# Edge stage of a graph network: edge indices loaded for one chunk at a time, in every turn

## The chip, the cores and the metric

One Trainium2 chip, one NeuronCore. The metric is the device time of one launch in microseconds (us). The kernel before took 3867.47 us, the median of three runs (3866.09, 3867.47 and 3883.02 us).

## What is computed

Four graph layers over 3,125 nodes of 128 features and 50,000 edges, whose destinations are sorted. The change lies in the edge stage of the first layer, which computes for every edge a message and eight attention scores:

```python
src, dst = (edge_index[0], edge_index[1])
x_src = node_features[src]
h = jax.nn.silu(edge_attr @ fc1 + b1)
h = jax.nn.silu(h @ fc2 + b2)
scale = h @ fc3 + b3
msg = jax.nn.silu(x_src @ W_node * scale + edge_sh @ W_sh)
alpha_in = jnp.concatenate([x_src[:, :SD], node_features[dst, :SD], edge_attr], axis=-1)
a = jax.nn.silu(alpha_in @ aW1 + ab1)
a = jax.nn.silu(a @ aW2 + ab2)
a = a @ aW3 + ab3
```

The products of the node features with `W_node` and with the source part of `aW1` are made once per node ahead of this stage and lie in DRAM as `rows0`, 256 floats a node. The edge stage gathers these rows by `src`. The message is then weighted, summed by destination and used by the rest of the first layer; the other three layers follow and are not touched.

## The kernel before, in words

`edge_messages` (phase `em`) works on 100 chunks of 512 edges (`NC`, `CE`), a chunk being 128 partitions by 4 edges. Each engine runs a loop whose body holds four turns, u = 0 to 3, one for each chunk c = 4i + u (`U` = 4 buffers). The order of work is written out by hand, engine by engine, and held together by semaphores that count named steps (`Steps`); `of(c, "A1")` is the count at which chunk c has passed step A1. Everything below is the branch `fast`, which this graph takes.

- **SP** issues all plain loads and stores in one queue, in program order. `load_indices` (L649) brings `src` and `dst` of two chunks into two of the four slots of `idx`. `load_features` (L654, L655, L657) brings edge features, spherical features and `ends`, the destinations as 16-bit integers repeated on 126 partitions (252 KB for two chunks). Both are issued in odd turns alone, for a pair of chunks p = u // 2: pair p = 0 in turn 1, pair p = 1 in turn 3. `load_table` (L663), `load_window` (L676, two small loads in turns 0 to 2 for a second task, the counting of edges between nodes), `store` (L667, the messages) and `store_window` (L681) fill the rest of the queue. A `value_load` (TENSOR_LOAD) reads a table or window position ahead of the loads that need it. `store(c, u)` waits for ACT's message of chunk c (L863), which ACT writes while the other engines are one or two turns ahead.
- **POOL** does nothing but gather: for each chunk it waits for step TG of chunk c - 4 (DVE L920, the last reader of the buffer `gs`), for the chunk's indices, and issues four indirect DMAs (L742) of 128 rows of 1 KB.
- **PE** per turn: feature products (L764, L765), the spherical product of the chunk before (L757, after step TS, DVE L923), the table product (L771, which needs DVE's `pick`), the gathered rows (L777), then the second half of the chunk before (L786, L792), the next layer (L803, L805), the turning of the scores (L798, which needs DVE's copy L916) and one or two batches of counts (L813).
- **DVE** per turn, in this order: `select` for the next chunk (L911, which needs `ends`), one-hot rows (L960, L961), then `finish` of the chunk before (L916, L917, L920, L923, L926).
- **ACT** per turn: the activations (L849), the message (L863) and a copy of counts (L870).

In what follows p0 and p1 are the two pairs' loads of `ends`: p0 is issued in turn 1 and first needed by the `select` that DVE runs in turn 3; p1 is issued in turn 3 and first needed by the `select` of the turn 1 that follows.

```python
if u % 2:
    sp.wait_ge(early.sem, early.of(c, "A1"))
    load_indices(c + U - 1, u // 2)
    sp.wait_ge(late.sem, late.of(c, "SH"))
    load_features(c + U - 1, u // 2, fast)
store(c, u)
```

Of the kernel before, what the change touches and what calls it, by code (L numbers as in the profile page):

```python
# [558 lines left out]
def edge_messages(k, a_all):  # L559
# [4 lines left out]
    U, NWI, NHI = NCU, NWU, NWU * NH  # L564
# [3 lines left out]
    with k.phase("em") as (sb, sem, block, hop):  # L568
# [9 lines left out]
        idx = sb("idx", [128, U, 8], I32)  # L578
# [7 lines left out]
        h1, h2, a1, a2 = (sb(n, [128, 2, CE]) for n in ("h1", "h2", "a1", "a2"))  # L586
        t1, t2, t3, msg = (sb(n, [128, 2, 4, D]) for n in ("t1", "t2", "t3", "msg"))
        w_in, made = sem("w_in"), sem("made")
        idx_in, feat_in, ends_in = ([sem(f"{n}{p}") for p in range(U // 2)] for n in ("idx_in", "feat_in", "ends_in"))
        tab_in = [sem(f"tab_in{u}") for u in range(U)]  # L590
        msg_out = [sem(f"msg_out{u}") for u in range(2)]
        rows_in = k.rows_in
        early = Steps(sem("early"), ["FC1", "A1", "FC2", "A2"], U)
# [29 lines left out]
        edges = d["sd"][0:EP, :].rearrange("(c p j) s -> c p (j s)", p=128, j=4)  # L623
# [3 lines left out]
        def both(eng, body):  # L627

            with eng.If(eng.value_load(k.fits[0:1, 0:1], min_val=0, max_val=1) == 1):
                body(True)  # L630
            with eng.If(eng.value_load(k.fits[0:1, 0:1], min_val=0, max_val=1) == 0):
                body(False)
# [12 lines left out]

        @block.sync
        def _(sp):
            def load_indices(c, p):
                sp.dma_start(idx[:, 2 * p:2 * p + 2, :], edges[bass.ds(c, 2), :, :].rearrange("c p q -> p c q")).then_inc(idx_in[p], 16)  # L649

            def load_features(c, p, fast):
                both_ = slice(2 * p, 2 * p + 2)
                for at in (0, EA):
                    sp.dma_start(feat[at:at + EA, both_, :], d["ea32"][bass.ds(c, 2), :, :].rearrange("c p q -> p c q")).then_inc(feat_in[p], 16)  # L654
                sp.dma_start(feat[EW_:SHW, both_, :], d["sh16"][bass.ds(c, 2), :, :].rearrange("c p q -> p c q")).then_inc(feat_in[p], 16)  # L655
                if fast:
                    sp.dma_start(ends[:, both_, :].rearrange("p c q -> p (c q)"),  # L657
                                 d["dst16"][bass.ds(c * CE, 2 * CE)].partition_broadcast(BM)).then_inc(ends_in[p], 16)

            def load_table(c, u):  # L660
                at = sp.value_load(k.bases[0:1, bass.ds(c, 1)], min_val=0, max_val=3 * (NP - WN))
                sp.wait_ge(early.sem, early.of(c - U, "A1"))
                sp.dma_start(tab[:, u, :], tabs[bass.ds(at, BM), :]).then_inc(tab_in[u], 16)  # L663

            def store(c, u):
                sp.wait_ge(act_msg.sem, act_msg.of(c, "MSG"))
                sp.dma_start(msgs[bass.ds(c, 1), :, :].rearrange("c p q -> (c p) q"),  # L667
                             msg[:, u % 2, :, :].rearrange("p j f -> p (j f)")).then_inc(msg_out[u % 2], 16)

            def load_window(i, v):  # L670
                w = NWI * i + v
                for h in range(NH):
                    at = sp.value_load(k.starts[0:1, bass.ds(w * NH + h, 1)], min_val=0, max_val=E)
                    if h == 0:
                        sp.wait_ge(keyed.sem, keyed.of(i - 1, "DL"))
                    sp.dma_start(k.sd[:, bass.ds(w, 1), 2 * TH * h:2 * TH * (h + 1)].rearrange("p w c -> p (w c)"),  # L676
                                 d["sd"][bass.ds(at, HS), :].rearrange("(p j) s -> p (j s)", j=TH)).then_inc(sd_in, 16)

            def store_window(i, v):
                sp.wait_ge(adj_ok.sem, adj_ok.of(i * NHI + NH * v + NH - 1, "ADJ"))  # L680
                sp.dma_start(d["adj"][bass.ds(i * NWI + v, 1), :, :].rearrange("w p c -> (w p) c"),  # L681
                             adj[:, v, 0:NB, :].rearrange("p b n -> p (b n)")).then_inc(adj_out[v], 16)

            def body(fast):
                for p in range(U // 2):
                    load_indices(2 * p, p)
                    load_features(2 * p, p, fast)
                if fast:
                    for u in range(U):
                        load_table(u, u)  # L690
                    for v in range(NWI):
                        load_window(0, v)
                with sp.Fori(0, NC // U - 1) as i:
                    for u in range(U):
                        c = U * i + u
                        if fast:
                            if u < NWI:
                                load_window(i + 1, u)
                            load_table(c + U, u)
                        if u % 2:  # L700
                            sp.wait_ge(early.sem, early.of(c, "A1"))
                            load_indices(c + U - 1, u // 2)
                            sp.wait_ge(late.sem, late.of(c, "SH"))
                            load_features(c + U - 1, u // 2, fast)
                        store(c, u)
                        if fast:
                            for v in {1: (0,), 3: (1, 2)}.get(u, ()):
                                store_window(i, v)
                for u in range(U):
                    store(NC - U + u, u)  # L710
                for v in range(NWI if fast else 0):
                    store_window(NC // U - 1, v)
                    sp.wait_ge(adj_out[v], 16 * (NC // U + 1))
                for u in range(2):
                    sp.wait_ge(msg_out[u], 16 * (NC // 2 + 1))

            k.clear_old(sp)
            for to, src in loads:
                sp.dma_start(to, src).then_inc(w_in, 16)
            for s in msg_out + adj_out:  # L720
                sp.sem_inc(s, 16)
            both(sp, body)

        @block.gpsimd
        def _(pool):
            pool.iota(iota_res[:, :], pattern=[[1, 128]], base=0, channel_multiplier=0,
                      allow_small_or_imprecise_dtypes=True).then_inc(made, 1)
            pool.iota(iota_key[:, :], pattern=[[1, 2 * KN]], base=-KEY0, channel_multiplier=0,
                      allow_small_or_imprecise_dtypes=True).then_inc(made, 1)
            pool.iota(base[:, :, :, :], pattern=[[WN, NW], [HN, NH], [0, TH]], base=0, channel_multiplier=0,  # L730
                      allow_small_or_imprecise_dtypes=True).then_inc(made, 1)

            def body(fast):
                with pool.Fori(0, NC // U) as i:
                    for u in range(U):
                        c = U * i + u
                        pool.wait_ge(dve_.sem, dve_.of(c - U, "TG"))
                        pool.sem_inc(hop["pool"], 1)
                        pool.wait_ge(idx_in[u // 2], (i + 1) * 16)
                        pool.sem_inc(hop["pool"], 1)  # L740
                        for j in range(4):
                            pool.indirect_dma_start(out=gs[:, u, j, :], out_offset=None, in_=d["rows0"],  # L742
                                                    in_offset=bass.IndirectOffsetOnAxis(ap=idx[:, u, 2 * j:2 * j + 1], axis=0)
                                                    ).then_inc(rows_in[u], 16)
                            if not fast:
                                pool.indirect_dma_start(out=gd[:, u, j, :], out_offset=None, in_=d["rows0d"],
                                                        in_offset=bass.IndirectOffsetOnAxis(ap=idx[:, u, 2 * j + 1:2 * j + 2], axis=0)
                                                        ).then_inc(rows_in[u], 16)

            both(pool, body)  # L750
# [2995 lines left out]
```

## Time and profile before

| what | us |
|---|---|
| median of the runs | 3867.47 |
| the profiled execution, its own time | 3892.66 |
| its span, first to last instruction | 3890.8 |
| edge stage, first to last message (L863) | 131.7 to 879.5 |
| PE busy in the span | 3408.9 (88%) |
| DVE busy | 1852.3 (48%) |
| ACT busy | 1555.0 (40%) |
| POOL busy | 1796.2 (46%) |

The span is one profiled execution on the one core; the time beside it is what that execution took in all. Matmuls are pipelined and their ends are modelled, so that PE's busy share is an upper figure. In rows of the time line a bracket gives how long the engine was idle before the instruction, and what ended it. SPq is the queue of SP; a DMA's row there lasts as long as its issue, not as its transfer. The profiled execution took 25 us more than the median.

### The profile page before, as it was taken

How to read it: one execution, taken by the hardware profiler on the slowest of the kernel's cores; microseconds unless marked ns; L12 is line 12 of the kernel's file. 1: busy time of each engine (PE TensorE's matmuls, PEld its weight loads, DVE VectorE, ACT ScalarE, POOL GpSimd, SP SyncE). 2: the span in 40 equal slices, each digit the busy share in tenths (PEclk: the TensorE clock that was granted, in tenths of full speed). 3: DMA queues.
4: the chain of work that ended last, by engine and by line, in shares of the span. 5: the costliest groups of instructions: out<-in, count | busy, mean ns of one | idle time of the engine just before them, and what ended most of it. 6: DMA issues, size and time to landing. Idle time of an engine off the chain costs nothing. (4 is left out here: it accounts for less than half of the span.)

```text
span 3890.8 us, 83052 instructions
## 1 busy us (share of the span) xinstructions
PE 3408.9 (88%) x23281; PEld 2110.1 (54%) x23281; DVE 1852.3 (48%) x5399; ACT 1555.0 (40%) x3573; POOL 1796.2 (46%) x1815
## 2 busy tenths in 40 slices
PE   4799999993764999999699999689999979999998
PEld 1566666662542556555455555445555535555554
DVE  6466666665754354444344444334444432353222
ACT  2455555551243454544245454344444331132112
POOL 0555555540034777775577777377777500000000
PEclk8899999996987999999799999899999989999999
DMA  3556656655757455554566666466656444542133
GB/s 104 144 170 174 178 173 180 177 151 127 226 180 213 114 129 128 128 130 104 142 171 178 173 173 179 105 162 159 158 156 158 123 153 174 179 155 107 50 123 124
DMA packets 673822, 586.67 MB, mean 151 GB/s; under 512 B 379103, under 2 KB 527621, under 8 KB 672901
## 3 DMA queue, kind: packets, MB, share of 16 engines
q1 hardware_dynamic: 579886, 377.56, 34.2%
q0 software_dynamic: 77008, 200.24, 19.0%
q10 hardware_dynamic: 16768, 6.91, 0.7%
q8 instruction: 79, 1.29, 0.1%
q14 instruction: 81, 0.66, 0.1%
HBM read 471.65 MB, written 112.79 MB: 150 GB/s over the span
## 5 line engine op out<-in xcount | busy, mean ns | idle before, releaser
L1967 POOL DMA_INDIRECT aw_y<-s_lrows,aw_src x1350 | 1331.8, 986 | 529.5 <-issue 389.2
L2943 PE MATMUL ps<-nl_adj,nl_table 126*128 126x504 bf16 (+1 forms) x3150 | 629.9, 356 | 2.3 <-DVE nl_table L3178 2.3
L742 POOL DMA_INDIRECT em_gs<-s_rows,em_idx x400 | 391.6, 979 | 366.3 <-DMA em_idx<-in_sd 254.1
L1994 PE MATMUL ps<-ident,aw_y 128*128 128x128 f32 x2700 | 409.6, 283 | 121.4 <-DVE aw_y L2330 60.8
L2943 PEld LDWEIGHTS ps<-nl_adj,nl_table 126*128 126x128 bf16 x3150 | 301.2, 96 | 297.6 <-issue 3.0
L2204 ACT ACTIVATE aw_yT<-ps 128x512 f32<-128x512 f32 x675 | 387.6, 596 | 168.5 <-PE ps L1994 166.7
L1994 PEld LDWEIGHTS ps<-ident,aw_y 128*128 128x128 f32 x2700 | 299.0, 142 | 251.1 <-issue 99.0
L2034 PE MATMUL ps<-aw_y,aw_pT 128*63 128x277 f32 x2700 | 367.5, 408 | 1.7 <-ACT aw_pT L2218 1.7
L2365 DVE COPY aw_axd<-ps 128x252 f32<-128x252 f32 x225 | 94.7, 421 | 542.0 <-PE ps L2051 524.4
L2018 PE MATMUL ps<-aw_yT,aw_qt 128*63 128x384 f32 x1800 | 332.7, 492 | 0.5 <-ACT aw_yT L2204 0.5
L2330 DVE TENSOR_TENSOR aw_y<-aw_y 128x768 f32<-128x768 f32 x225 | 213.9, 951 | 187.9 <-DMA aw_y<-s_lrows,aw_src 184.5
L2218 ACT ACTIVATE aw_pT<-ps 128x381 f32<-128x381 f32 x225 | 110.2, 490 | 451.4 <-PE ps L2026 421.6
L2034 PEld LDWEIGHTS ps<-aw_y,aw_pT 128*63 128x63 f32 x2700 | 173.5, 136 | 136.4 <-issue 44.2
L2226 ACT ACTIVATE aw_agr<-ps,aw_inv 127x277 f32<-127x277 f32 x225 | 110.9, 493 | 324.4 <-PE ps L2034 323.9
L849 ACT ACTIVATE em_h<-ps,em_bias 128x512 f32<-128x512 f32 x200 | 137.2, 686 | 172.3 <-PE ps L803 160.4
L849 ACT ACTIVATE em_a<-ps,em_bias 128x512 f32<-128x512 f32 x200 | 137.5, 688 | 117.0 <-PE ps L777 99.0
L961 DVE TENSOR_SCALAR em_oh_key<-em_iota_key,em_key 128x546 bf16<-128x546 int16 x450 | 169.5, 377 | 0.0
L2018 PEld LDWEIGHTS ps<-aw_yT,aw_qt 128*63 128x63 f32 x1800 | 107.3, 137 | 85.1 <-issue 83.0
L2026 PEld LDWEIGHTS ps<-ident,aw_p 127*128 127x128 f32 x675 | 70.7, 142 | 134.2 <-issue 134.2
L2211 ACT ACTIVATE aw_p<-ps,aw_neg 127x384 f32<-127x384 f32 x225 | 131.4, 584 | 8.1 <-DVE aw_neg L2348 2.0
L764 PE MATMUL ps<-em_feat,em_fc 32*128 32x512 f32 x200 | 113.8, 649 | 22.2 <-DMA em_feat<-in_sh 21.2
L813 PE MATMUL ps<-em_oh_key,em_oh_res 128*128 128x273 bf16 x900 | 132.5, 282 | 0.0
(374 smaller groups left out, 5757.4 us busy)
## 6 DMA issues: line engine op xcount, KB each, us to landing
nl_adj<-s_adj SPq DMA_DIRECT2D x20, 3100.8 KB
aw_geoS<-s_geoS SPq DMA_DIRECT2D x450, 94.5 KB
nl_adj<-s_adj SPq DMA_DIRECT2D x15, 2325.6 KB
ws_msg<-s_msg SPq DMA_DIRECT2D x75, 384.0 KB, 3.8
aw_qt<-s_qt SPq DMA_DIRECT2D x225, 126.0 KB
s_msg<-em_msg SPq DMA_DIRECT2D x100, 256.0 KB, 2.9
aw_y<-s_lrows,aw_src POOLq DMA_INDIRECT x1350
s_adj<-em_adj SPq DMA_DIRECT2D x75, 258.4 KB
```

Source lines behind the costliest of these rows:

```text
L742: pool.indirect_dma_start(out=gs[:, u, j, :], out_offset=None, in_=d["rows0"], in_offset=bass.IndirectOffsetOnAxis(ap=idx[:, u, 2 * j:2 * ...
L813: m = nc.tensor.matmul(k.ps[:, ADJ + q, 0:KN], oh_res[:, o, j, :], oh_key[:, o, j, q * KN:(q + 1) * KN], start=j == 0, stop=j == TH - 1)
L849: nc.scalar.activation(to[:, u % 2, :], k.ps[:, bank, :], ACT.Silu, bias=bias[:, col:col + 1]).then_inc(act_.sem, 1)
L961: nc.vector.tensor_scalar(oh_key[:, o, j, :], iota_key[:, :], key[:, v, q:q + 1], None, ALU.is_equal).then_inc(s, 1)
L1967: pool.indirect_dma_start(out=y[:, u, j, 0:W], out_offset=None, in_=table, in_offset=bass.IndirectOffsetOnAxis(ap=src[:, u, j:j + 1], axis ...
L1994: m = nc.tensor.transpose(k.ps[:, FEATURES[n], q * 128:(q + 1) * 128], y[:, u, j, what * D:(what + 1) * D], k.ident[:, :])
L2018: m = nc.tensor.matmul(rows_(v), qt[:, u, v, t, :], yT[:, SLOT[u], t, v * HS:(v + 1) * HS], start=False, stop=t == 1)
L2034: m = nc.tensor.matmul(k.ps[64 * v:64 * v + HW, SUM, 0:SW], pT[:, SLOT[u], j, 64 * v:64 * v + HW], y[:, u, v * TH + j, 0:SW], start=j == 0 ...
L2204: nc.scalar.activation(yT[:, SLOT[u], :, :].rearrange("p t s -> p (t s)")[:, n * 512:(n + 1) * 512], k.ps[:, FEATURES[n], :], ACT.Copy).th ...
L2211: nc.scalar.activation(p[:, SLOT[u], :], k.ps[0:M, SCORE[u], 0:HS], ACT.Exp, bias=neg[:, u:u + 1], scale=SCALE, accum_out=den[:, u:u + 1]) ...
L2330: nc.vector.tensor_tensor(y[:, u, :, D:2 * D], y[:, u, :, W - D:W], bc(y[:, u, :, G0:G0 + 1], [128, T, D]), ALU.mult).then_inc(ready.sem, 1)
L2943: m = nc.tensor.matmul(k.ps[:, bank(i, p), 0:cols * WN], source[:, p, q, b, :], adj[:, a % 2, 0:cols, b * WN:(b + 1) * WN], start=b == 0 a ...
```

## The change

The index load covers one chunk and stands at the head of every turn, ahead of the windows and the table, with its own semaphore for each of the four slots; POOL waits for its chunk's semaphore. The wait for step A1 that protects the slot stands ahead of it. Four loads of 4 KB take the place of two of 8 KB in a round of four turns, and in the prologue.

```diff
-        idx_in, feat_in, ends_in = ([sem(f"{n}{p}") for p in range(U // 2)] for n in ("idx_in", "feat_in", "ends_in"))
+        feat_in, ends_in = ([sem(f"{n}{p}") for p in range(U // 2)] for n in ("feat_in", "ends_in"))
+        idx_in = [sem(f"idx_in{u}") for u in range(U)]
...
-            def load_indices(c, p):
-                sp.dma_start(idx[:, 2 * p:2 * p + 2, :], edges[bass.ds(c, 2), :, :].rearrange("c p q -> p c q")).then_inc(idx_in[p], 16)
+            def load_indices(c, u):
+                sp.dma_start(idx[:, u, :], edges[bass.ds(c, 1), :, :].rearrange("c p q -> (c p) q")).then_inc(idx_in[u], 16)
...
                 for p in range(U // 2):
-                    load_indices(2 * p, p)
+                    for u in range(2 * p, 2 * p + 2):
+                        load_indices(u, u)
                     load_features(2 * p, p, fast)
...
                         c = U * i + u
+                        sp.wait_ge(early.sem, early.of(c, "A1"))
+                        load_indices(c + U, u)
                         if fast:
                             if u < NWI:
                                 load_window(i + 1, u)
                             load_table(c + U, u)
                         if u % 2:
-                            sp.wait_ge(early.sem, early.of(c, "A1"))
-                            load_indices(c + U - 1, u // 2)
                             sp.wait_ge(late.sem, late.of(c, "SH"))
                             load_features(c + U - 1, u // 2, fast)
                         store(c, u)
...
-                        pool.wait_ge(idx_in[u // 2], (i + 1) * 16)
+                        pool.wait_ge(idx_in[u], (i + 1) * 16)
```

SP's queue before, from the start of a round (L693) through turn 1 up to the features of p0; the rows left out are window and table loads with their reads of positions:

```order
L693 ISA
...
L663 DMA em_tab<-s_tab 126x128
L667 ISA [waits em_act_msg]
L667 DMA s_msg<-em_msg 128x512
...
L663 DMA em_tab<-s_tab 126x128
L649 ISA [waits em_early]
L649 DMA em_idx<-in_sd 128x2x8
L703 ISA
L654 ISA [waits em_late]
L654 DMA em_feat<-in_ea 32x2x512 x2
```

The same stretch of SP's queue with the change:

```order
L695 ISA
L650 ISA [waits em_early]
L650 DMA em_idx<-in_sd 128x8
...
L668 ISA [waits em_act_msg]
L668 DMA s_msg<-em_msg 128x512
L698 ISA
L650 ISA [waits em_early]
L650 DMA em_idx<-in_sd 128x8
...
L664 DMA em_tab<-s_tab 126x128
L705 ISA
L655 ISA [waits em_late]
L655 DMA em_feat<-in_ea 32x2x512 x2
```

Turn 0 has gained an index load ahead of its store; in turn 1 the index load has moved from behind the table to the head of the turn, so that between the store of turn 0 and the features of turn 1 there stands one index load as before.

POOL's queue before, one round (each batch of four gathers is one chunk; em_dve counts DVE's steps, TG among them):

```order
L742 DMA em_gs<-s_rows,em_idx 128x256 [waits em_idx_in0]
L742 DMA em_gs<-s_rows,em_idx 128x256 x3
L737 ISA
L742 DMA em_gs<-s_rows,em_idx 128x256 [waits em_dve,em_idx_in0]
...
L742 DMA em_gs<-s_rows,em_idx 128x256 [waits em_dve,em_idx_in1]
```

And with the change:

```order
L744 DMA em_gs<-s_rows,em_idx 128x256 [waits em_idx_in0]
L744 DMA em_gs<-s_rows,em_idx 128x256 x3
L739 ISA
L744 DMA em_gs<-s_rows,em_idx 128x256 [waits em_dve,em_idx_in1]
...
L744 DMA em_gs<-s_rows,em_idx 128x256 [waits em_dve,em_idx_in2]
...
L744 DMA em_gs<-s_rows,em_idx 128x256 [waits em_dve,em_idx_in3]
```

Every chunk's gathers now wait for a load of their own; their number, size and order are the same.

## Rows read from the trace of the kernel before

**Rows 1.** Stretch view of the edge stage: busy us by engine, clock, DMA share, GB/s.

```profile
130.00:880.00 750.00, 729.35 (x5039) 494.05 (x5037) 494.43 (x1723) 409.96 (x643) 376.26 (x384) 0.97 0.60 170
```

**Rows 2.** Waits of POOL and of PE in the stage: total us, times, longest.

```profile
POOL em_gs L742 <- DMA em_idx<-in_sd: 254.1, 49, 12.7
...
PE ps L777 <- DMA em_gs<-s_rows,em_idx: 2.2, 2, 1.3
```

**Rows 3.** Waits of DVE and of PE in the stage, the same columns.

```profile
DVE em_pick L911 <- DMA em_ends<-s_dst: 103.8, 36, 4.3
...
PE ps L798 <- DVE em_a L916: 17.4, 24, 2.2
```

**Rows 4.** Time line of one round around p0: start us, duration, engine, line.

```profile
406.50 0.39 SPq L663 DMA_DIRECT2D em_tab<-s_tab  x1
406.63 0.63 ACT L863 ACTIVATE em_msg<-em_t 128x512 f32<-128x512 f32 x1
...
411.44 0.69 DVE L920 TENSOR_TENSOR em_t<-em_t,em_gs 128x512 f32<-128x512 f32 x1
...
411.99 0.40 SPq L649 DMA_DIRECT2D em_idx<-in_sd  x1
...
412.66 0.82 SPq L654 DMA_DIRECT2D em_feat<-in_ea  x2
...
414.16 0.34 SPq L657 DMA_DIRECT2D em_ends<-s_dst  x1
...
414.53 0.94 POOL L742 DMA_INDIRECT em_gs<-s_rows,em_idx  x1 [5.50 <-DMA em_idx<-in_sd]
...
415.78 0.95 POOL L742 DMA_INDIRECT em_gs<-s_rows,em_idx  x1 [0.30 <-issue]
...
417.89 0.35 DVE L911 TENSOR_SCALAR em_pick<-em_ends,em_node 126x512 bf16<-126x512 int16 x1 [3.56 <-DMA em_ends<-s_dst]
...
419.47 0.28 DVE L916 COPY em_a<-ps 104x128 f32<-104x128 f32 x1
```

**Rows 5.** The same round around p1, turn 3 to turn 1.

```profile
420.38 0.69 DVE L920 TENSOR_TENSOR em_t<-em_t,em_gs 128x512 f32<-128x512 f32 x1
...
426.66 0.69 DVE L920 TENSOR_TENSOR em_t<-em_t,em_gs 128x512 f32<-128x512 f32 x1
...
427.00 0.34 SPq L657 DMA_DIRECT2D em_ends<-s_dst  x1
...
428.01 0.94 POOL L742 DMA_INDIRECT em_gs<-s_rows,em_idx  x1 [3.62 <-DMA em_idx<-in_sd]
...
430.81 0.35 DVE L911 TENSOR_SCALAR em_pick<-em_ends,em_node 126x512 bf16<-126x512 int16 x1 [1.22 <-DMA em_ends<-s_dst]
...
433.06 0.29 DVE L916 COPY em_a<-ps 104x128 f32<-104x128 f32 x1 [0.54 <-PE ps L792]
```

**Rows 6.** A round whose second gather came late: p0, then p1.

```profile
712.79 0.34 SPq L657 DMA_DIRECT2D em_ends<-s_dst  x1
...
716.10 0.94 POOL L742 DMA_INDIRECT em_gs<-s_rows,em_idx  x1 [2.04 <-issue]
...
716.36 0.35 DVE L911 TENSOR_SCALAR em_pick<-em_ends,em_node 126x512 bf16<-126x512 int16 x1 [3.32 <-DMA em_ends<-s_dst]
...
723.70 0.95 POOL L742 DMA_INDIRECT em_gs<-s_rows,em_idx  x1 [0.30 <-issue]
...
725.77 0.34 SPq L657 DMA_DIRECT2D em_ends<-s_dst  x1
...
730.76 0.35 DVE L911 TENSOR_SCALAR em_pick<-em_ends,em_node 126x512 bf16<-126x512 int16 x1 [2.67 <-DMA em_ends<-s_dst]
```

**Rows 7.** A long wait of PE in turn 3, and two turns 0 in the stretch view.

```profile
479.50 0.31 PE L798 MATMUL ps<-ident,em_a 104*128 104x104 f32 x1 [1.15 <-DVE em_a L916]
...
480.00:490.00 10.00, 10.00 (x46) 7.03 (x45) 5.91 (x24) 3.05 (x5) 4.58 (x6) 0.66 0.55 152
811.00:821.00 10.00, 10.00 (x47) 7.08 (x46) 6.17 (x24) 3.00 (x5) 4.80 (x6) 0.66 0.58 153
```

## The prediction

> **What bounds the kernel now.** I read the stretch view of the edge stage first: PE is busy for 729.35 of 750 us, its granted clock is 0.97 and the DMA engines are busy for 0.60 of the time [rows 1]. So PE is the bound, and only what makes PE wait, or slows its clock, can move the time. Then the waits, for the resource that the change is about: POOL waits 254.1 us in 49 waits for index loads, but PE waits only 2.2 us, in two waits, for gathered rows [rows 2]. The idle time of POOL is large and costs nothing: a chunk's rows are gathered well ahead of their use. What does reach PE is another load. DVE waits 103.8 us in 36 waits for `ends`, and PE waits 17.4 us in 24 waits, one per round, for DVE's copy L916 [rows 3].
>
> The time line of a round shows how these belong together [rows 4]. SP's store of turn 0 can go when ACT's message ends, at 406.63 + 0.63 = 407.26. From there SP runs through its queue without a wait that binds: windows, table, index load (411.99), features (412.66), `ends` of p0 (414.16). These land and free DVE's `pick` at 417.89, 3.73 us after the issue. DVE was idle for 3.56 us and now does one-hot rows and the copy L916 (419.47), for which PE waits. Any delay of the landing of p0 goes to PE at full size. For p1 the order is the same, but there is room: `pick` starts at 430.81, 3.81 us after the issue at 427.00, and the copy that follows it still waits 0.54 us for PE [rows 5].
>
> The three things to ask of the change are therefore: when does SP issue p0 and p1, how long do they take to land, and what does PE's clock do if the wait grows.
>
> **SP's queue.** Four index loads a round take the place of two. Turn 1 keeps one between the store of turn 0 and p0, as does turn 3 ahead of p1: nothing. Turn 2 gains one, ahead of a store that waits for a message anyway: nothing. Turn 0 gains one ahead of its store. The table load there ends its issue at 406.50 + 0.39 = 406.89, so 0.37 us of room lie ahead of the message's end at 407.26 [rows 4]. An index load holds SP for 0.40 us (its own issue) to 0.67 us (start to start of what follows) [rows 4]. The store, and p0 behind it, come later by 0.03 to 0.30 us; I take 0.2, as other instructions surround it here too. Over 24 rounds: 24 x 0.2 = 5 us. The prologue issues two loads more, 2 x 0.67 = 1 us. Together **6 us**. The wait for A1 that now heads each turn binds nowhere: the gathers that it protects are read one turn or more ahead of where SP stands, and the table load waited for the same step.
>
> **When POOL gathers.** This is what really changes. Today the indices of a pair arrive just as p0 or p1 is issued: the first gather starts at 414.53, 0.37 us after the issue of p0, after 5.50 us of idleness [rows 4], and at 428.01, 1.01 us after p1 [rows 5]. With indices there a turn or more ahead, POOL waits for step TG alone, the end of L920. Gathers come 1.25 us apart (414.53, 415.78) [rows 4]. For the chunk of turn 1, L920 ends at 411.44 + 0.69 = 412.13, so its four gathers start near 412.2, 413.4, 414.7 and 415.9: across the features (412.66) and p0. Before, two stood in that place (414.53, 415.78); two are added ahead. For turn 2, L920 ends at 421.07 [rows 5]: gathers from 421.2 to 424.9, the last one 2.1 us ahead of p1; for turn 3 they start at 427.4 instead of 428.01.
>
> What does a gather in that place cost? The trace holds one accident that tells [rows 6]. In one round POOL lost 2.04 us between its first two gathers. While p0 flew there was one gather less: it freed `pick` after 716.36 - 712.79 = 3.57 us instead of 3.73. And the last gather slid to 723.70, 2.07 us ahead of p1: p1 took 730.76 - 725.77 = 4.99 us instead of 3.81, that is 1.18 more.
>
> - **p0**, two gathers more: 0.16 us each by the one row, 1.18 us each by the other, 0.3 to 2.4 us together. I take 1.0: they stand ahead of the load, with the features, like the one that cost 1.18, but the first of them transfers before the features do. 24 x 1.0 = **24 us** (8 to 57). A small gain is not excluded, should only gathers behind the issue count: one less of them at 0.16 us is -4 us.
> - **p1** gets the very pattern of the accident: +1.18 us, less the 0.54 us of room, 0.6 us. Where PE ran turn 0 at the low clock the room is larger and nothing is lost; I count 13 rounds: **8 us** (0 to 15).
>
> **The clock.** After a wait of 1.15 us PE ran turn 0 at a mean granted clock of 0.66: some 6.8 of 10 us at 1.2 instead of 2.4 GHz, 3.4 us of work lost; the last such turn shows the same 0.66 [rows 7]. Eight of the 24 turns 0 have such a fall. Over the stage 0.97 means 3% of 750 us = 22 us [rows 1], 2.8 us a fall. Of the five waits of PE for L916 above 1 us (of the 24 [rows 3]) four were followed by a fall, of the 19 shorter ones four. With 1.2 us on each wait all 24 lie above 1 us: at four in five that is 11 falls more, 31 us. As this share rests on five waits, I take **12 us** (0 to 31).
>
> **Sum.** 6 + 24 + 8 + 12 = 50 us. The profiled execution took 3892.66 us, so it would take 3943; against the median of 3867.47, which lies 25 us lower, 3917. This case's own range: 6 + 8 = 14 us to 6 + 57 + 15 + 31 = 109 us, 3881 to 3976.
>
> **Two small loads for one.** By the rows a split load costs SP its issue and nothing else, as no one on the path waits for the indices: POOL's 254.1 us of waits stand against 2.2 us of PE's [rows 2]. The Trainium skill, "DMA: Bandwidth & Descriptors", section "Anatomy of one DMA", speaks against it: it gives each DMA a fixed part of about 2 us whatever its size (measured on POOL's path), so 48 more loads would be an estimated 96 us if they stood in line. By that rule the sum would be 6 + 96 = 102 us and the time about 3970; the rows put this fixed part beside other work.
>
> **Rivals.**
> - *It fits in.* The DMA engines are idle 40% of the stage [rows 1]. If the early gathers only fill that, p0 and p1 land as now and SP's 6 us remain, with at most a few falls of the clock: 3873, up to 3886. For it: 0.16 us per gather in one row. Against: 1.18 in the other [rows 6]. It decides if DVE's waits for `ends` stay near their 103.8 us [rows 3].
> - *Faster.* p0 lands sooner. The load of 256 pieces that goes out 0.67 us ahead of the features [rows 4] is halved and gone elsewhere, and fewer gathers follow behind `ends`. If p0 gains 0.5 us, 24 x 0.5 = 12 us return of PE's 17.4 us [rows 3], and three falls less give 8: 3867 - 20 = 3847; the utmost is all waits and all falls, 17 + 22 = 39 us, 3828. It decides if DVE's waits for `ends` fall below 90 us. Against: two gathers now stand ahead of it. The Trainium skill's "Perfetto Trace Analysis", section "DMA Optimizations", has this as a rule: splitting DMAs into smaller chunks may let the whole finish sooner where the DMA engines are generally idle.
> - *Index loads in line.* A gather that started an index load's time too late, 414.53 - 411.99 = 2.5 us [rows 4], for each of 48 more loads would cost 120 us, 3987, if PE stood behind it; with four turns between gather and use this is remote.
>
> **How the numbers follow.** Forecast 0.57, fits in 0.26, faster 0.13, loads in line 0.04. A measurement of this kernel can tell about 0.5%, 19 us. Slower by more: 0.04 and the forecast without its lowest end, 0.58 in all. Within: fits in, 0.03 of the forecast and half of the faster case, 0.35. Faster by more: the other half, 0.07. The range 3856 to 3950 leaves out the forecast's upper end, the loads in line and the better half of the faster case, some 2 in 10.
>
> **What would show it.** In the changed profile POOL's waits for index loads should be nearly gone, replaced by waits for DVE L920, and gathers should start within 0.5 us of its end. SP should issue p0 6.9 to 7.2 us after the message of turn 0 ends, where it is 414.16 - 407.26 = 6.90 now. `pick` should start 4.7 us or more after p0 and near 5 us after p1, DVE's waits for `ends` go from 103.8 us to some 140 us; PE's waits for L916 should grow from 17.4 us to 35 us or more, and the stage's clock fall below 0.97. Landings as now would prove the contention wrong; PE waiting for gathered rows would prove the reading of the slack wrong.

## Result: 0.7% slower

Timed side by side, sixteen runs each: 3907.82 us median with the change (3889.82 to 3919.01), 3881.91 us before (3859.4 to 3896.39). The ratio is 1.0070, with a 95% interval of 1.0051 to 1.0089: 27 us (20 to 35). The forecast was 50 us in its likeliest case. The profiled execution's span is 3912.2 us, 21.4 us over the one of before.

Waits in the edge stage, total us, times, longest. The lines of the source now lie two further down than before (L742 is L744, L798 is L800, L911 is L913, L916 is L918, L920 is L922, L923 is L925, L926 is L928), those of SP's loads one (the features are L655 and L656, `ends` is L658):

```profile
POOL em_gs L744 <- DVE a_all L928: 258.8, 87, 6.8
...
POOL em_gs L744 <- DMA em_idx<-in_sd: 14.1, 3, 6.0
...
PE ps L800 <- DVE em_a L918: 29.1, 26, 2.8
...
DVE em_pick L913 <- DMA em_ends<-s_dst: 101.3, 31, 6.1
DVE em_pick L913 <- PE ps L805: 36.3, 8, 4.6
```

POOL no longer waits for indices: 254.1 us in 49 waits [rows 2] have become 14.1 in three, and it waits for DVE instead. But no one needed that: its idle time is the same. What reaches PE has grown, from 17.4 us [rows 3] to 29.1. DVE's waits for `ends` seem to have shrunk from 103.8 us; eight of them, 36.3 us, are booked to PE here, but `pick` needs no step as late as L805, and each of the eight ends 0.22 to 0.23 us after `ends` has landed. Counted with such waits, and one more of 5.1 us, they grew: 142.7 us in place of 118.2, since three of before, 14.4 us, were booked to PE as well.

One round of the changed kernel on the time line, p0 and then p1:

```profile
569.20 0.63 ACT L865 ACTIVATE em_msg<-em_t 128x512 f32<-128x512 f32 x1 [0.40 <-DVE a_all L928]
569.34 0.38 SPq L664 DMA_DIRECT2D em_tab<-s_tab  x1
570.00 0.35 SPq L668 DMA_DIRECT2D s_msg<-em_msg  x1
...
570.62 0.34 SPq L650 DMA_DIRECT2D em_idx<-in_sd  x1
...
573.85 0.69 DVE L922 TENSOR_TENSOR em_t<-em_t,em_gs 128x512 f32<-128x512 f32 x1
...
575.18 0.18 DVE L928 TENSOR_TENSOR a_all<-ps,em_ab 128x32 f32 x1
575.29 0.82 SPq L655 DMA_DIRECT2D em_feat<-in_ea  x2
...
575.42 0.94 POOL L744 DMA_INDIRECT em_gs<-s_rows,em_idx  x1 [1.38 <-DVE a_all L928]
...
576.67 0.95 POOL L744 DMA_INDIRECT em_gs<-s_rows,em_idx  x1 [0.30 <-issue]
576.79 0.34 SPq L658 DMA_DIRECT2D em_ends<-s_dst  x1
...
577.92 0.95 POOL L744 DMA_INDIRECT em_gs<-s_rows,em_idx  x1 [0.30 <-issue]
...
581.34 0.35 DVE L913 TENSOR_SCALAR em_pick<-em_ends,em_node 126x512 bf16<-126x512 int16 x1 [4.59 <-PE ps L805]
582.91 0.29 DVE L918 COPY em_a<-ps 104x128 f32<-104x128 f32 x1
...
583.25 0.31 PE L800 MATMUL ps<-ident,em_a 104*128 104x104 f32 x1 [1.25 <-DVE em_a L918]
...
589.35 0.95 POOL L744 DMA_INDIRECT em_gs<-s_rows,em_idx  x1 [0.30 <-issue]
...
590.65 0.34 SPq L658 DMA_DIRECT2D em_ends<-s_dst  x1
...
595.02 0.35 DVE L913 TENSOR_SCALAR em_pick<-em_ends,em_node 126x512 bf16<-126x512 int16 x1 [2.10 <-DMA em_ends<-s_dst]
...
596.60 0.28 DVE L918 COPY em_a<-ps 104x128 f32<-104x128 f32 x1
```

The index load now stands at 570.62, five us ahead of the features, and the gathers run from 575.42 on, across the features and p0, where before the first came after p0 [rows 4]. p0 frees `pick` 4.55 us after its issue (581.34 - 576.79); before it was 3.73. PE waits 1.25 us for the copy that follows. For p1 the last gather of the chunk before starts at 589.35, 1.30 us ahead of the load; it takes 4.37 us, and the copy behind it no longer waits for PE: the room of 0.54 us [rows 5] is used up.

Messages of ACT in the stage: shape, count, first and last start.

```profile
L865 ACT ACTIVATE em_msg<-em_t x100: 618/629/634, 133.0 to 899.9; 128x512 f32<-128x512 f32 x100
```

The first message comes 1.3 us later than before (131.7), the last 20.5 us (879.5): nearly all of the span's 21.4 us is made in this stage. Taking the starts of the 100 messages from the time lines of both executions, and the mean distance of each to the next by its place in the round, tells where:

| from message to message | before, us | changed, us | times | difference, us |
|---|---|---|---|---|
| turn 0 to 1 | 6.41 | 6.30 | 25 | -2.8 |
| 1 to 2 (holds the wait for p0) | 9.43 | 9.86 | 25 | +10.8 |
| 2 to 3 (holds the turn after that wait) | 6.83 | 7.12 | 25 | +7.1 |
| 3 to 0 (holds p1) | 7.54 | 7.71 | 24 | +4.1 |

The third line is PE's clock. Its median is 6.21 us in both; only rounds in which the granted clock fell exceed 7 us, 8 of them before and 10 now.

### The profile page after: what moved, and what is told of

The parts are those of the page before. It is cut to its first block and busy times, and to the rows that moved or that the text cites. A ratio compares the mean times of both kernels' runs of the same rounds, so it can differ in the third digit from the quotient of the medians.

```text
span 3912.2 us, 83200 instructions
## 1 busy us (share of the span) xinstructions
PE 3419.9 (87%) x23281; PEld 2114.4 (54%) x23281; DVE 1845.3 (47%) x5399; ACT 1554.2 (40%) x3573; POOL 1792.3 (46%) x1815
## 5 line engine op out<-in xcount | busy, mean ns | idle before, releaser
L744 POOL DMA_INDIRECT em_gs<-s_rows,em_idx x400 | 387.5, 969 | 387.9 <-DVE a_all L928 258.8
```

## Experiments

The same readings, taken from the time line of every kernel, run through this section. *p0 leaves* is the mean time from the end of turn 0's message to the issue of p0, *p0 lands* the mean time from that issue to `pick` (24 rounds), *falls* the number of turns 0 with a fallen clock (2 to 3 over 7 us). *PE waits* is the total of PE's wait for the copy L916 in the view of waits. The ratio is that of the runs to the kernel before, with its 95% interval. All but the ratio come from one profiled execution of each kernel. What lies behind the last message, which no edit here touches, took 3010 to 3029 us in these ten executions, so that a stage and the runs of its kernel can differ by up to some 20 us.

| kernel | p0 leaves | p0 lands | PE waits | falls | first to last message | ratio |
|---|---|---|---|---|---|---|
| before | 7.01 | 4.02 | 17.4 | 8 | 747.8 | 1 |
| the change | 7.01 | 4.53 | 29.1 | 10 | 767.0 | 1.0070 (1.0051 to 1.0089) |
| e1 split in place | 7.47 | 4.29 | 34.9 | 16 | 786.1 | 1.0085 (1.0066 to 1.0103) |
| e2 pair loads, early | 6.63 | 5.12 | 32.3 | 10 | 767.3 | 1.0054 (1.0034 to 1.0074) |
| e3 odd gathers held | 7.02 | 4.26 | 25.2 | 5 | 751.5 | 1.0048 (1.0029 to 1.0068) |
| e4 POOL waits for TS | 6.86 | 4.71 | 29.7 | 11 | 769.4 | 1.0051 (1.0034 to 1.0068) |
| e5 change, features first | 2.94 | 5.31 | 0 | 0 | 682.1 | 0.9836 (0.9809 to 0.9862) |
| e6 before, features first | 2.98 | at most 4.33 | 0 | 0 | 683.7 | 0.9857 (0.9833 to 0.9881) |
| e7 change, half rows | 6.86 | 4.20 | 16.0 | 3 | 732.3 | 0.9989 (0.9974 to 1.0005) |
| e8 before, half rows | 7.05 | 3.98 | 16.4 | 8 | 744.8 | 0.9986 (0.9974 to 0.9998) |

The theory to be tested: the early gathers share the DMA engines with the features and `ends` and lengthen their flight. Its main rival: the loads themselves, four small ones for two, cost the time.

**e1: the loads split, but left in their old place.**

```diff
-                            load_indices(c + U - 1, u // 2)
+                            load_indices(c + U - 1, u - 1)
+                            load_indices(c + U, u)
```

> The kernel before, with the pair's index load split into two loads of one chunk each, at its old place just ahead of the features. Theory (the early gathers lengthen the flight of ends): gathers come as late as before, so ends lands as before (mean of p0 near 4.0 us, of p1 near 4.1 us after the issue); one more issue of about 0.4 us stands ahead of p0 and p1, which PE waits out for p0 in 24 rounds: 3 to 10 us over the kernel before, ratio 1.001 to 1.003. Rival (four small loads in place of two cost it, by their issue on SP or in the DMA engines): the whole loss of the change is here, ratio 1.005 to 1.009.

```profile
589.99 0.39 SPq L664 DMA_DIRECT2D em_tab<-s_tab  x1
590.56 0.86 SPq L650 DMA_DIRECT2D em_idx<-in_sd  x2
...
591.69 0.81 SPq L655 DMA_DIRECT2D em_feat<-in_ea  x2
...
592.88 0.94 POOL L745 DMA_INDIRECT em_gs<-s_rows,em_idx  x1 [7.66 <-DMA em_idx<-in_sd]
593.19 0.34 SPq L658 DMA_DIRECT2D em_ends<-s_dst  x1
...
597.40 0.35 DVE L914 TENSOR_SCALAR em_pick<-em_ends,em_node 126x512 bf16<-126x512 int16 x1 [4.62 <-PE ps L806]
```

That is the time line of a round. The expectation missed: 33 us instead of at most 10. From index load to features SP now takes 1.13 us (590.56 to 591.69) in place of 0.67 [rows 4]; p0 leaves 0.46 us later and lands 0.27 us later besides. Part of this is a gather again: the first one now starts in the last us ahead of p0 in every round (592.88 against 593.19 here), where before it came 0.37 us behind [rows 4]. These 0.73 us are in the distance from message 1 to 2 (10.11 us against 9.43, 17 us over 25 rounds). Twice as many falls of the clock, 16, add 22 us (2 to 3: 7.70 us against 6.83). So the rival's runs came out, but not by its reason: the changed kernel has as many loads and does not send p0 later. What e1 shows is the price of lateness on this path: less than half a microsecond of SP's queue ahead of `ends`, with what follows from it, costs as much as the whole change (the intervals overlap).

**e2: the early gathers alone, with two pair loads a round.**

```diff
+                        if u % 2 == 0:
+                            sp.wait_ge(early.sem, early.of(c + 1, "A1"))
+                            load_indices(c + U, u // 2)
...
-                            sp.wait_ge(early.sem, early.of(c, "A1"))
-                            load_indices(c + U - 1, u // 2)
```

> The kernel before, with its two pair loads a round moved to the heads of turns 0 and 2; no load more. Theory (early gathers): POOL gathers as with the change, one chunk at a time behind step TG; p0 lands 4.4 to 4.7 us after its issue, PE's waits for L916 grow from 17.4 to 25 us or more, ratio 1.004 to 1.009. Rival (the number of loads costs it): two loads a round as before, ratio 0.998 to 1.002, p0 near 4.0 us.

```profile
567.87 1.03 POOL L743 DMA_INDIRECT em_gs<-s_rows,em_idx  x1 [0.30 <-issue]
568.23 0.84 SPq L654 DMA_DIRECT2D em_feat<-in_ea  x2
...
569.21 0.95 POOL L743 DMA_INDIRECT em_gs<-s_rows,em_idx  x1 [0.30 <-DVE a_all L927]
569.76 0.34 SPq L657 DMA_DIRECT2D em_ends<-s_dst  x1
...
570.47 0.95 POOL L743 DMA_INDIRECT em_gs<-s_rows,em_idx  x1 [0.30 <-issue]
...
575.50 0.35 DVE L912 TENSOR_SCALAR em_pick<-em_ends,em_node 126x512 bf16<-126x512 int16 x1 [5.11 <-DMA em_ends<-s_dst]
```

In this round p0 took 5.74 us with gathers throughout. On average p0 leaves 0.38 us sooner than before, as no index load stands ahead of it, and still frees `pick` 0.7 us later: it lands at 5.12 us, beyond the 4.4 to 4.7 expected. No load was added, and the loss is that of the change (the intervals overlap). This tells the two theories apart: the early gathers cost it, not the number of loads.

**e3: the change, with the odd chunks' gathers held until `ends` has landed.**

```diff
+                        if fast and u % 2:
+                            pool.wait_ge(ends_in[u // 2], (i + 1) * 16)
+                            pool.sem_inc(hop["pool"], 1)
```

> The change, with POOL's gathers of odd chunks held until ends of their pair has landed (a wait more on POOL, all loads as with the change). Theory (early gathers): no gather flies beside p0, which lands 3.3 to 3.7 us after its issue; PE's waits for L916 fall to 5 to 14 us; the gathers of turn 2 now come later and stand ahead of p1 more closely, p1 stays at 4.5 us or more. Ratio to the kernel before 0.995 to 1.001. Rival (loads or their place on SP): nothing on SP has changed, ratio 1.005 to 1.009 as with the change.

```profile
562.79 0.95 POOL L747 DMA_INDIRECT em_gs<-s_rows,em_idx  x1 [0.30 <-issue]
563.66 0.82 SPq L655 DMA_DIRECT2D em_feat<-in_ea  x2
...
565.17 0.34 SPq L658 DMA_DIRECT2D em_ends<-s_dst  x1
...
569.24 0.35 DVE L916 TENSOR_SCALAR em_pick<-em_ends,em_node 126x512 bf16<-126x512 int16 x1 [4.11 <-DMA em_ends<-s_dst]
...
569.79 1.06 POOL L747 DMA_INDIRECT em_gs<-s_rows,em_idx  x1 [6.05 <-DMA em_ends<-s_dst]
```

A miss in all its numbers, though p0 moved the way that the theory has it. Nothing on SP was touched, and p0 lands 0.27 us sooner than with the change, at 4.26 us. But 3.3 to 3.7 us were expected of a flight without gathers beside it, and PE's waits are 25.2 us, not 5 to 14. The round shows why it was no such flight: the chunk before still sends a gather at 562.79, 2.4 us ahead of p0 and 0.9 us ahead of the features. A fit over 138 flights of p0 (the kernel before, the change, e1 to e4), by the number of gathers begun in each microsecond around the issue, gives 3.6 us without any, and for each gather 0.3 to 0.4 us if begun 4 to 2 us ahead, 0.5 in the last us ahead, 0.2 in the first us behind, little between 2 and 1 us ahead (each within some 0.1; a scatter of 0.39 us is left). It is a correlation, not a test, but it puts e3 at 4.3 us. The time, 1.0048, cannot be told from the change's. In the profile the stage is only 3.7 us longer than before, with 5 falls, and the whole span 18.2 us; 13 of these lie behind the last message. So e3 does not show by its time that gathers held back give the loss back.

**e4: the change, POOL waiting for step TS in place of TG.**

```diff
-                        pool.wait_ge(dve_.sem, dve_.of(c - U, "TG"))
+                        pool.wait_ge(dve_.sem, dve_.of(c - U, "TS"))
```

> The change, with POOL waiting for step TS (the end of DVE L923 of before) in place of TG (L920), one DVE instruction of 0.69 us later. In the changed profile gathers start 0.88 us after the end of TG's instruction, which is also 0.06 us after the end of the last instruction of finish, so two readings are open. First reading (POOL takes about 0.9 us from a semaphore to its first gather): the first gather moves 0.7 us later, to 0.9 us after TS; one gather less ahead of p0, p0 0.1 to 0.4 us sooner, ratio 1.002 to 1.006. Second reading (DVE's run of instructions holds POOL's gather until finish is done): the first gather stays where it is, ratio 1.005 to 1.009.

```profile
544.13 0.69 DVE L925 TENSOR_TENSOR em_t<-em_t,ps 128x512 f32<-128x512 f32 x1
544.74 0.18 DVE L928 TENSOR_TENSOR a_all<-ps,em_ab 128x32 f32 x1
...
545.79 1.08 POOL L744 DMA_INDIRECT em_gs<-s_rows,em_idx  x1 [3.17 <-DVE a_all L928]
```

The first gather now starts 0.97 us after the end of TS (544.82 to 545.79), and no longer at the end of L928. With the change it was 0.88 us after the end of TG (574.54 to 575.42 above). So POOL takes some 0.9 us from a step of DVE to its first gather; DVE's run does not hold it. The other half of the expectation fell: p0 lands at 4.71 us, not sooner. Each chunk's gathers moved by 0.7 us. So in 23 of 24 rounds, 14 with the change, a gather now starts in the last us ahead of p0, where the fit has the highest price, and the last gather of the chunk before came nearer with it, to some 2.8 us ahead in most rounds. The ratio, 1.0051, lies in what either reading expected and decides nothing; that it lies in the first one's range is luck, as p0 is not sooner.

**e5 and e6: features and `ends` ahead of windows and table, on the change and on the kernel before.**

```diff
+                        if u % 2:
+                            sp.wait_ge(late.sem, late.of(c, "SH"))
+                            load_features(c + U - 1, u // 2, fast)
                         if fast:
                             if u < NWI:
                                 load_window(i + 1, u)
                             load_table(c + U, u)
-                        if u % 2:
-                            sp.wait_ge(late.sem, late.of(c, "SH"))
-                            load_features(c + U - 1, u // 2, fast)
```

That is e5; e6 moves the same lines, with the index load ahead of them, in the kernel before.

> The change, with the features and ends issued ahead of the windows and the table in odd turns: p0 leaves SP some 3.5 us sooner, p1 some 1 us sooner. Theory (what binds is the landing of ends, and the early gathers cost only through it): DVE's pick no longer waits for p0, PE's waits for L916 fall from 29.1 to under 5 us, turn 3 takes 1.3 us less or more, the falls of the clock become rare; 35 to 60 us faster than the kernel before, ratio 0.984 to 0.992. Rival (early gathers or the loads also slow PE or DVE in some other way): ratio above 0.992 although pick no longer waits.

> The kernel before with the same move (index load, features and ends ahead of windows and table in odd turns). Theory: with room ahead of pick the early gathers cost nothing, so this one and the change with the same move take the same time within 0.2%, both 0.984 to 0.992 of the kernel before. Rival (the change costs by itself, by its loads or by the gathers): this one is 0.005 or more below the other.

A round of e5:

```profile
562.93 0.82 SPq L655 DMA_DIRECT2D em_feat<-in_ea  x2
...
564.44 0.34 SPq L658 DMA_DIRECT2D em_ends<-s_dst  x1
...
569.52 0.35 DVE L913 TENSOR_SCALAR em_pick<-em_ends,em_node 126x512 bf16<-126x512 int16 x1 [0.90 <-DMA em_ends<-s_dst]
...
572.20 0.29 DVE L918 COPY em_a<-ps 104x128 f32<-104x128 f32 x1 [1.03 <-PE ps L794]
```

The waits of `pick` for `ends` in e5:

```profile
DVE em_pick L913 <- DMA em_ends<-s_dst: 52.5, 43, 4.7
```

And in e6:

```profile
DVE em_pick L911 <- DMA em_ends<-s_dst: 10.1, 12, 4.3
```

These two settle the route. With p0 issued 4 us sooner PE no longer waits for the copy, no turn 0 falls to the low clock, and both kernels are faster by some 60 us, in e5 a little beyond the expected 35 to 60. In e5 the early gathers still lengthen the flight, to 5.31 us, and `pick` waits 52.5 us against 10.1 in e6, where it mostly finds its data there. But 1.03 us of room lie behind it (the copy waits for PE again), and so the two take the same time: 682.1 and 683.7 us from first to last message, ratios whose intervals overlap. The contention is there and costs nothing that these runs can tell when `ends` is early. These two also beat both kernels of this case.

**e7 and e8: half rows, on the change and on the kernel before.**

```diff
-                            pool.indirect_dma_start(out=gs[:, u, j, :], out_offset=None, in_=d["rows0"],
+                            pool.indirect_dma_start(out=gs[:, u, j, 0:D], out_offset=None, in_=d["rows0d"],
...
-                    m = nc.tensor.matmul(k.ps[:, AB, j * 128:(j + 1) * 128], gs[:, u, j, D:2 * D] if fast else ga[:, u % 2, j, :],
+                    m = nc.tensor.matmul(k.ps[:, AB, j * 128:(j + 1) * 128], gs[:, u, j, 0:D] if fast else ga[:, u % 2, j, :],
```

> The change, but each gather brings 128 floats a row in place of 256 (64 KB in place of 128 KB, as many rows), and both readers use that half: the source part of the attention's first layer is left out. When gathers start is not changed. Theory (gathers beside features and ends lengthen their flight): p0 lands 3.8 to 4.2 us after its issue in place of 4.53; PE's waits for L916 near 18 to 24 us; ratio to the kernel before 0.997 to 1.003. Rival (it is the loads, or the number of gathers, not their bytes): p0 stays near 4.5 us, ratio 1.005 or more.

> The kernel before with the same half rows (the source part of the attention's first layer is left out): the control for the change with half rows. Theory: p0 lands 3.6 to 3.9 us after its issue in place of 4.02, ratio to the kernel before 0.994 to 0.999, and the two kernels with half rows lie 0.001 to 0.004 apart in place of 0.007. Rival: they lie 0.007 apart as the full ones do.

What these two kernels leave out is more than the expectations say: the rows gathered by `src` are those of `rows0d`, the destination part of `aW1`, and both readers use them, so the products of the source nodes with `W_node` and with the source part of `aW1` are missing, and the result is not the reference's.

PE's wait for the copy in e7:

```profile
PE ps L800 <- DVE em_a L918: 16.0, 26, 1.4
```

And in e8:

```profile
PE ps L798 <- DVE em_a L916: 16.4, 25, 1.4
```

With half the bytes per gather, and as many gathers and loads at the same places, the change costs nothing that the runs can tell: 0.9989 and 0.9986, PE's waits equal within 0.4 us. p0 lands 0.22 us apart in place of 0.51; in e8 it gained less than expected (3.98, not 3.6 to 3.9). The remaining 0.22 us are made up as p0 leaves 0.19 us sooner in e7, for which no run shows a reason. So the bytes of the early gathers make more than half of what p0 loses, and neither their count alone nor the loads make the change's time. The 12.5 us between the two stages are falls of the clock, 3 against 8 after waits of the same size.

## Why the prediction came out as it did

- **What bounds.** PE, and through it the landing of `ends`: shown by e5 and e6, where earlier `ends` take away PE's waits for the copy and the falls of the clock, some 60 us. The lateness of the index loads was rightly read as idle time that costs nothing. But what hangs on p0 was taken too small: the prediction put all waits and all falls at 39 us at the utmost, and e5 and e6 return 64 and 56. Its list of PE's waits lacks one. PE's weight loads (PEld) wait a second time in each round of the kernel before, for the spherical product L757, which needs DVE L923, three instructions behind the copy:

```profile
PEld ps L757 <- DVE em_t L923: 17.5, 24, 0.8
```

PE's own rows count this time as busy. In e5 and e6 no such wait is listed, and the distance from message 1 to 2 falls from 9.43 us to 7.31 and 7.30, 53 us over the rounds. In the changed kernel this second wait is as long as before (17.2 us), so the loss of the change is not in it.

- **SP, 6 us.** The prologue's share is there (first message 1.3 us later). The 5 us of the loop are not: p0 leaves 7.01 us after the message in both kernels. The store of turn 0 does start later, 0.27 us after the message in place of 0.17, but a load of one chunk holds SP for less (0.34 us at 570.62, against 0.40 [rows 4]), and turn 1 gives the time back.
- **When POOL gathers.** Step TG releases it, as forecast, and its waits for indices are gone. But the gathers were placed at the end of L920; POOL needs 0.9 us more (e4), so that the last gather of the chunk of turn 2 started 1.30 us ahead of p1, not 2.1, and the first one of turn 1 1.37 us ahead of p0 in the round above, not 2.0. Over all rounds 2.6 gathers start in the four us ahead of p0, where before there was none, 1.5 of them in the last two, and 0.4 fewer in the first us behind. The count was thus no smaller than forecast; each gather costs less. With the fit's figures these give some 0.6 us together, against 0.51 measured.
- **p0, 24 us.** This term was taken twice too large: p0 lands 0.51 us later, not 1.0, and the distance that holds its wait grew by 10.8 us. The step that had it too large is the price of a gather, 0.5 us, taken between two single rows: the 1.18 us read from one accident [rows 6] was the upper end of the scatter, by its landing the longest flight of p1 in all 24 rounds, and a gather moved away from behind p0 counts as well.
- **p1, 8 us.** 4.1 us: the room was used up as forecast, but `pick` started some 4.5 us after the load, not 5.
- **The clock, 12 us.** 7.1 us in the profile. The rule taken from five waits, that four in five waits above 1 us bring a fall, was too strong: with the change 14 of the 24 waits were above 1 us, and 7 were followed by one.
- **Sum.** 1.3 + 10.8 + 7.1 + 4.1 - 2.8 = 20.5 us in the profile's stage, 27 us in the runs, against 50. The mechanism was right; the terms of p0, p1 and the clock were each too large by about two, SP's by more, all in the same direction. That the time, 3907.82 us, came within 10 us of the forecast 3917 is luck: the median of the kernel before rose by 14 us from three runs to sixteen (3867.47 to 3881.91), and that covers for the loss being half as large.
- **Two small loads for one.** The Trainium skill, "DMA: Bandwidth & Descriptors", section "Anatomy of one DMA", gives each DMA a fixed part; here that part lay beside other work, as e2 without the 48 loads loses as much as the change with them, and e7 with them takes the time of e8 without. Its section "Issuing engines are not separate DMA queues" has it that DMAs of all issuing engines run on the same 16 engines and interleave. The traces agree: with POOL's early gathers p0 of e5 takes 5.31 us, where e6, which issues it at the same time, has it in 4.33 at most.
- **The rival that it gets faster** had behind it, in a sentence beside it, the rule of "Perfetto Trace Analysis", section "DMA Optimizations", of the Trainium skill, that splitting may let the whole finish sooner where the DMA engines are generally idle. Here the DMA engines were busy for 0.60 of the stage [rows 1]. The indices did come in time (POOL's waits for them fell from 254.1 us to 14.1), and the gathers that this let go earlier made another load, needed first, land later.

What stays open: why flights with the same gathers around them differ from round to round (a scatter of 0.39 us is left in the fit), and how the runs of e3 and e4 divide between p0, p1, the clock and what lies behind the stage, as their intervals overlap the change's.

## What to carry to other kernels

A transfer that is waited for with no room should leave first; everything else, also that which only removes someone's idle time, belongs behind it. Before letting an engine start its DMAs earlier, look at what is in flight at the new time, and whether that is on the path: idle time of the gathering engine was worth nothing here, the quiet moment that it left to `ends` was worth 27 us. And put the load that binds ahead of the small ones in its queue: that was worth some 60 us.

## What the runs showed of the hardware

- Lateness can more than double itself through the clock: in the profile of e1 0.73 us a round were 17 us by themselves, and 22 us more came from turns 0 partly at 1.2 GHz (16 falls in place of 8; the stage's mean granted clock is 0.94, it was 0.97 [rows 1]).

```profile
130.00:920.00 790.00, 753.61 (x5053) 515.58 (x5053) 492.06 (x1725) 409.47 (x642) 372.55 (x384) 0.94 0.56 161
```

- PE's falls follow its waits loosely: pooling the kernel before, the change and e1 to e4, 48 of 86 waits of 1 us or more were followed by a fall in the next turn, 12 of 58 shorter ones, and none of the 48 rounds without a wait (e5, e6).
- From a semaphore's step to its first gather POOL took 0.88 to 0.97 us in the rounds shown, and 0.88 to 0.89 us at the median of the 100 chunks of the change and of e4; the view of waits books it to whatever DVE instruction ended last by then.
